# Differences of neighbouring keys for the first softmax: made in the adjacency layout and fetched from HBM

## The edit

The subtraction leaves the softmax. While the adjacency steps are laid out, SyncE loads the keys of 832 edge places and two neighbours to each of 128 partitions, VectorE subtracts neighbours (833 columns, to bf16) right after it has released the gathers of the search, and SyncE keeps the 106497 differences in HBM. In the softmax one transfer fetches them to 128 partitions of 6657 bf16 columns (for every head again), and the 13 pieces of the keys are fetched behind it on the same queue. The scans wait for the differences and the turned logits only; the wait for the keys and the four small operations that read them stand behind the scans.

```diff
--- before.py
+++ after.py
@@ -955,6 +955,9 @@
                   for k in ("dst",)}
     with ExitStack() as ctx:
         first_i = B.sb(ctx, "first_i", [P, 1], I32)
+        run_keys = B.sb(ctx, "run_keys", [P, STEPS + 2])
+        resets = B.sb(ctx, "resets_of_rows", [P, STEPS + 1], BF16)
+        keyed, reset_made, reset_kept = (B.count("adj_" + n) for n in ("keyed", "resets", "resets_kept"))
         first = B.sb(ctx, "first", [P, 1])
         ones = B.sb(ctx, "a_ones", [P, P])
         diag = B.sb(ctx, "diag", [P, A_COLS, P])
@@ -981,7 +984,13 @@
             @block.sync
             def _(eng):
                 eng.dma_start(first_i[:, :], table_rows["dst"][:, 0:1], allow_slow_non_contiguous=True).then_inc(dma.sem, 16)
+                eng.dma_start(run_keys[:, :], bass.AP(tensor=B.keys.tensor, offset=0, ap=[[STEPS, P], [1, STEPS + 2]])).then_inc(keyed.sem, 16)
                 eng.wait_ge(dma.sem, dma.at(16))
+                eng.wait_ge(reset_made.sem, reset_made.at(1))
+                eng.dma_start(B.resets[0:P * STEPS].rearrange("(p s) -> p s", p=P), resets[:, 0:STEPS]).then_inc(reset_kept.sem, 16)
+                eng.dma_start(B.resets[P * STEPS:P * STEPS + 1].rearrange("(p s) -> p s", p=1), resets[P - 1:P, STEPS:STEPS + 1]
+                              ).then_inc(reset_kept.sem, 16)
+                eng.wait_ge(reset_kept.sem, reset_kept.at(32))
 
             @block.gpsimd
             def _(eng):
@@ -1017,6 +1026,8 @@
                 link(eng.tensor_scalar(row_f[:, :], row_f[:, :], -1.0, 0.0, ALU.add, ALU.max))
                 link(eng.tensor_copy(row_i[:, :], row_f[:, :]))
                 link(eng.tensor_scalar(row_f[:, :], row_f[:, :], float(EDGES_PER_ROW), None, ALU.mult))
+                eng.wait_ge(keyed.sem, keyed.at(16))
+                eng.tensor_tensor(resets[:, :], run_keys[:, 1:STEPS + 2], run_keys[:, 0:STEPS + 1], ALU.subtract).then_inc(reset_made.sem, 1)
                 for c in range(TARGETS):
                     eng.wait_ge(found[c].sem, found[c].at(16))
                     link(eng.tensor_scalar(junk[:, :], hay[:, c, :], target[:, c:c + 1], 0.0, ALU.is_lt, ALU.add,
@@ -1049,6 +1060,9 @@
         po.advance(1)
         pe.advance(2)
         dma.advance(16)
+        keyed.advance(16)
+        reset_made.advance(1)
+        reset_kept.advance(32)
         for c in found:
             c.advance(16)
 
@@ -2497,26 +2511,21 @@
         carry_row = B.sb(ctx, "carry_row", [1, 2 * R])
         carry = B.sb(ctx, "carry", [R, 2])
         stage = B.sb(ctx, "stage", [P, 2, batch * R])
-        pe, act, ve, dma, staged, early, apart = (
-            B.count("seg_" + n) for n in ("pe", "act", "ve", "dma", "staged", "early", "apart"))
+        pe, act, ve, dma, staged = (B.count("seg_" + n) for n in ("pe", "act", "ve", "dma", "staged"))
         pieces = [(lo, L + 2 if lo + 1024 > L else lo + 512) for lo in range(0, L, 512)]
-        EARLY = (len(pieces) + 1) // 2
-        split = EARLY * 512 - 1
+        reset_in = B.count("seg_reset_in")
         lg = logits[:, 0:STEPS * heads].rearrange("p (s t h) -> p t h s", s=slices, h=heads)
         ex = extra[:, :].rearrange("p (s t c) -> p t c s", s=slices, c=EXTRA)
-        chain_n = 15
+        chain_n = 14
         ops = 1
         with nc.Block() as block:
             @block.sync
             def _(eng):
+                eng.dma_start(reset[:, :], bass.AP(tensor=B.resets.tensor, offset=0, ap=[[0, heads], [L, slices], [1, L + 1]])
+                              ).then_inc(reset_in.sem, 16)
                 for c, (lo, hi) in enumerate(pieces):
                     eng.dma_start(key[:, lo:hi], bass.AP(tensor=keys, offset=lo, ap=[[0, heads], [L, slices], [1, hi - lo]])
-                                  ).then_inc((early if c < EARLY else dma).sem, 16)
-
-            @block.gpsimd
-            def _(eng):
-                eng.wait_ge(early.sem, early.at(16 * EARLY))
-                eng.tensor_tensor(reset[:, 0:split], key[:, 1:split + 1], key[:, 0:split], ALU.subtract).then_inc(apart.sem, 1)
+                                  ).then_inc(dma.sem, 16)
 
             @block.tensor
             def _(eng):
@@ -2529,12 +2538,12 @@
                         ins = eng.transpose(B.ps[0:R, at:at + P],
                                             stage[:, j % 2, m * R:(m + 1) * R], B.ident[:, :])
                     ins.then_inc(pe.sem, 1)
-                eng.wait_ge(ve.sem, ve.at(4))
+                eng.wait_ge(ve.sem, ve.at(3))
                 eng.wait_ge(act.sem, act.at(n_batch))
                 for c in range(4):
                     ins = eng.transpose(B.ps[0:1, c * 128:c * 128 + R], ends[:, c:c + 1], B.ident[0:R, 0:R])
                 ins.then_inc(pe.sem, 1)
-                eng.wait_ge(ve.sem, ve.at(12))
+                eng.wait_ge(ve.sem, ve.at(11))
                 for c in range(2):
                     ins = eng.transpose(B.ps[0:R, 512 + c:512 + c + 1], carry_row[:, c * R:(c + 1) * R],
                                         B.ident[0:1, 0:1])
@@ -2580,18 +2589,16 @@
                         eng.wait_ge(pe.sem, pe.at(j - 1))
                     eng.tensor_copy(stage[:, j % 2, :].rearrange("p (t h s) -> p t h s", t=batch, h=heads),
                                     lg[:, j * batch:(j + 1) * batch, :, :]).then_inc(staged.sem, 1)
-                eng.wait_ge(early.sem, early.at(16 * EARLY))
-                eng.wait_ge(dma.sem, dma.at(16 * (len(pieces) - EARLY)))
-                link(eng.tensor_tensor(reset[:, split:L + 1], key[:, split + 1:L + 2], key[:, split:L + 1], ALU.subtract))
-                eng.wait_ge(apart.sem, apart.at(1))
+                eng.wait_ge(act.sem, act.at(n_batch))
+                eng.wait_ge(reset_in.sem, reset_in.at(16))
+                link(eng.tensor_tensor_scan(fw[:, :], reset[:, 0:L], lt[:, :], -BIG, ALU.add, ALU.max))
+                link(eng.tensor_tensor_scan(backwards(lt[:, :]), backwards(reset[:, 1:L + 1]), backwards(fw[:, :]),
+                                            -BIG, ALU.add, ALU.max))
+                eng.wait_ge(dma.sem, dma.at(16 * len(pieces)))
                 eng.tensor_tensor(ends[:, 2:3], key[:, L:L + 1], key[:, 1:2], ALU.subtract)
                 eng.tensor_copy(ends[:, 3:4], reset[:, 0:1])
                 eng.tensor_scalar(end_keys[:, 0:1], key[:, 1:2], -1.0, None, ALU.mult)
                 eng.tensor_copy(end_keys[:, 1:2], key[:, L:L + 1])
-                eng.wait_ge(act.sem, act.at(n_batch))
-                link(eng.tensor_tensor_scan(fw[:, :], reset[:, 0:L], lt[:, :], -BIG, ALU.add, ALU.max))
-                link(eng.tensor_tensor_scan(backwards(lt[:, :]), backwards(reset[:, 1:L + 1]), backwards(fw[:, :]),
-                                            -BIG, ALU.add, ALU.max))
                 eng.tensor_copy(ends[:, 0:1], fw[:, L - 1:L])
                 link(eng.tensor_copy(ends[:, 1:2], lt[:, 0:1]))
                 eng.wait_ge(pe.sem, pe.at(n_batch + 1))
@@ -2626,9 +2633,8 @@
         pe.advance(2 * n_batch + 2)
         act.advance(2 * n_batch + 2)
         ve.advance(chain_n + n_batch * ops)
-        dma.advance(16 * (len(pieces) - EARLY))
-        early.advance(16 * EARLY)
-        apart.advance(1)
+        reset_in.advance(16)
+        dma.advance(16 * len(pieces))
         staged.advance(n_batch)
 
 
@@ -3059,6 +3065,7 @@
         B.spool = B.dram("spool", [STEP_GROUPS * P, WIDE])
         B.local_rows = B.dram("local_rows", [STEPS_PAD * P], BF16)
         B.adj = B.dram("adj", [BLOCKS * P, A_WIDE])
+        B.resets = B.dram("resets", [P * STEPS + 1], BF16)
         B.masks = B.dram("masks", [STEPS, MASK_WIDE])
         B.row_masks = B.dram("row_masks", [PORTIONS, ROW_WIDE])
         B.maxima = B.dram("maxima", [P * STEPS, 8])
```

## The computation

```python
scores = jnp.sum(Q[tgt] * K[src], axis=-1) / math.sqrt(DK)
smax = jax.ops.segment_max(scores, tgt, num_segments=n)
sexp = jnp.exp(scores - smax[tgt])
ssum = jax.ops.segment_sum(sexp, tgt, num_segments=n)
alpha = sexp / (ssum[tgt] + 1e-16)
messages = alpha[:, :, None] * V[src]
...
```

## Where the time went without the edit

| what | value |
|---|---|
| median of 3 runs | 5993.08 us (5987.95 to 6163.51) |
| profiled execution, its own time | 6002.97 us |
| its span in the trace | 6001.2 us |
| busy PE / DVE / ACT / POOL | 4177.3 / 4335.3 / 2693.3 / 3716.4 us |
| POOL indirect DMA of the later layers (L1759) | 2519.4 us busy, 2496 issues |
| the two scans of the first softmax (L2592, L2593) | 14.01 and 14.02 us |

### Its profile

The page is one execution under the profiler, slowest core; times in us unless marked ns, Lnnn a source line. Parts: engine busy times, 40 slices in busy tenths (PEclk is TensorE's granted clock), DMA queues, the critical chain, the costliest instruction groups (busy, mean ns, idle before and its releaser), DMA issues. The chain is left out here.

```text
span 6001.2 us, 111484 instructions
## 1 busy us (share of the span) xinstructions
PE 4177.3 (70%) x22034; PEld 3497.3 (58%) x22035; DVE 4335.3 (72%) x10830; ACT 2693.3 (45%) x6544; POOL 3716.4 (62%) x3882
## 2 busy tenths in 40 slices
PE   2577777747988985676676567777675677777649
PEld 2466666646764554666666556666664566666634
DVE  5888888877774137777777687777777777777764
ACT  0455555536542002545455535555554345454551
POOL 2777777744540007777777477777774777777730
PEclk7899999888999996667677666666666666666769
DMA  3577777753554743333333233333331333333317
GB/s 83 164 207 217 211 218 208 218 146 116 149 161 122 273 155 96 89 86 89 86 89 87 52 85 92 85 91 89 86 89 45 86 81 82 81 82 81 86 38 261
DMA packets 491373, 729.33 MB, mean 122 GB/s; under 512 B 79995, under 2 KB 309969, under 8 KB 491022
## 3 DMA queue, kind: packets, MB, share of 16 engines
q0 software_dynamic: 123968, 282.81, 19.5%
q1 hardware_dynamic: 239888, 354.30, 19.0%
q10 hardware_dynamic: 127166, 88.94, 4.8%
HBM read 601.60 MB, written 124.16 MB: 121 GB/s over the span
## 5 line engine op out<-in xcount | busy, mean ns | idle before, releaser
L1759 POOL DMA_INDIRECT rows<-scratch_gat,index x2496 | 2519.4, 1009 | 1388.5 <-issue 739.5
L2082 PE MATMUL sums<-xr,hot_t 128*128 x5016 | 1034.7, 373 | 268.0 <-DVE z L2002 228.6
L2082 PEld LDWEIGHTS sums<-xr,hot_t 128*128 128x128 f32 x5016 | 919.8, 275 | 322.2 <-issue 303.9
L2136 PE MATMUL sums<-mix,vhot 128*128 128x128 f32 x4992 | 1082.2, 385 | 0.9 <-issue 0.2
L922 POOL DMA_INDIRECT rows<-scratch_kv,index_ring x832 | 838.9, 1008 | 260.7 <-issue 250.5
L2136 PEld LDWEIGHTS sums<-mix,vhot 128*128 128x128 f32 x4992 | 949.1, 283 | 39.2 <-issue 0.2
L1832 ACT ACTIVATE moved_sums<-sums x624 | 372.6, 597 | 1143.0 <-PE sums L2136 1082.8
L2002 DVE TENSOR_TENSOR z<-sums,rows 128x512 f32<-128x512 f32 x624 | 428.4, 686 | 545.9 <-DMA rows<-scratch_gat,index 492.1
L1822 ACT ACTIVATE vhot<-iota,edge_local 128x128 f32<-128x128 f32 x2496 | 788.6, 390 | 0.0
L1356 PE MATMUL sums<-at_hot,lo_hot 128*128 128x200 f32 x2496 | 570.4, 377 | 3.8
L1988 DVE TENSOR_TENSOR mix<-rows,alpha 128x256 f32<-128x256 f32 x1248 | 471.8, 419 | 66.2 <-PE sums L2136 21.7
(11 more groups left out here) (511 smaller groups left out, 5751.7 us busy)
## 6 DMA issues: line engine op xcount, KB each, us to landing
piece<-scratch_adj SPq DMA_DIRECT2D x90, 1280.0 KB, 6.3
local_ring<-scratch_local_rows SPq DMA_DIRECT2D x159, 512.0 KB
scratch_spool<-rows ACTq DMA_DIRECT2D x208, 256.0 KB
vals<-scratch_spool SPq DMA_DIRECT2D x208, 256.0 KB, 2.6
scratch_adj<-stage SPq DMA_DIRECT2D x25, 1600.0 KB
rows<-scratch_gat,index POOLq DMA_INDIRECT x2496
local_ring<-scratch_local_rows ACTq DMA_DIRECT2D x53, 512.0 KB
mask<-scratch_masks SPq DMA_DIRECT2D x234, 80.1 KB
```

What stands on the lines that cost most here:

```text
L1759: eng.indirect_dma_start(rows[:, slot, q, k * LINE:(k + 1) * LINE], None, table, bass.IndirectOffsetOnAxis(ap=index[:, slot, s:s + 1], axis=0)
L2082: ins = eng.matmul(B.ps[:, at + k * D:at + (k + 1) * D], hot_t[:, slot, k * P:(k + 1) * P], queries[:, bass.ds(at_block, D)], start=True, ...
L2136: ins = eng.matmul(B.ps[:, bass.ds(of_block * D, D)], hot[:, v % MIXES, k * P:(k + 1) * P], mix[:, v % MIXES, k * D:(k + 1) * D], start=Fa ...
```

## Expected

The keys' fetch was taken to bound the first softmax's start; the scan would start 16 to 18.7 us earlier, the layout work fit into idle time, gathers wait up to 1 us: net 5993 - 16 = 5977 us, range 5967 to 5991.

## On the chip

Run time went down by 0.58%.

| | before | changed |
|---|---|---|
| median of 6 runs each | 5990.8 us | 6039.43 us |
| lowest | 5985.09 us | 5948.08 us |
| ratio changed / before | | 0.9942, 95% interval 0.9923 to 0.9962 |

The ratio says 35 us less (23 to 46).

A forecast was written before the change was run, and what follows sets the result against it.

The forecast's parts named there:

- The removed GpSimd work has no price: First softmax: GpSimd's half of the subtraction ended at 1314.17 us, before the last keys at 1319.66; its removal got no term.
- The differences land 9.6 to 15.2 us after they are asked for: Softmax fetch: 1.70 MB asked for from 1291.86 us lands between about 1301.5 and 1307.1; scan 16 to 18.7 us earlier.
- the 3.3 us allowed: Start of the softmax fetch: about 3.3 us pass before data flows, taken from the keys' first seven pieces.
- with the engines full: Fast case of the softmax fetch: the differences take 6.3 us, against 11.9 us at the keys' 143 GB/s, busy share 0.53.
- The keys, fetched behind the differences, cost nothing: Softmax: 3.41 MB of keys land near 1331 us, before the second scan ends at 1333 to 1336; no wait.
- Making the differences fits into the layout: Adjacency layout: about 0.9 us of subtraction fits into VectorE's 3.84 us idle; load and store may delay gathers up to 1 us.
- Rows cut into 512-byte pieces, the way to the other side: Softmax fetch at 36 GB/s: differences land about 1343 us, scan 20 us later, 6013 us; slower by over 2%: chance 0.01.

## Looking back

### Why the prediction was right about the direction and wrong about the size

The main cause of the measured outcome, 35 us less (ratio 0.9942; 0.9926 when repeated), is not the fetch of ready-made differences. It is that the change removes GpSimd's one subtraction of f32 from f32 into bf16 from the program. With it the 2496 indirect DMA issues of the GATv2 gathers take 956 to 958 ns in the median, without it 945 or 946 ns, in all eleven traces taken, and these passes are bound by those issues: the three last 3583 us (mean of five traces with it) or 3557 us (mean of six without), 26 us, as much as the 2496 issues are shorter in all (2516.4 and 2490.5 us). Taking only that subtraction off GpSimd and giving it to VectorE, in the kernel before, made the kernel faster by 0.43% (0.9957, 0.9937 to 0.9976), though its softmax stage grew by 4 us; with the whole change and that subtraction put back beside it, off the path, the passes took 3583.0 us again. The other part is the softmax stage, 97.0 to 85.0 us, 12 us. What runs ahead of the softmax was shorter too, by 1 to 5 us: it began at 1290.0 and 1291.9 us before, at 1287.0 and 1288.9 changed. 12 + 26 and these few make 39 to 43 us, beside the measured 35 (23 to 46) and, repeated, 44 (31 to 57). The forecast of 16 us was all for the softmax stage.

- **The removed GpSimd work has no price (wrong, the step that failed).** The prediction saw that GpSimd's half of the subtraction was over 5 us before VectorE's began and gave its removal nothing. In time it was indeed off the path; but the sum had terms for the softmax and the layout alone, and no term for what an instruction does to others of its engine far away. The runs showed 26 us in its place. Why its presence makes issues longer, even those 55 us into the program and over 1200 us before it runs, no run here tells; shown is that the subtraction does it at one column and 0.20 us as at 3583 (956 ns), and that a memset in its place doesn't (945 ns).
- **The differences land 9.6 to 15.2 us after they are asked for (too short).** Their last row was in after 17.6 us and the scan began after 18.85, so it came 12.6 us sooner instead of 16 to 18.7. The start-up was smaller than the 3.3 us allowed (the first row moved 1.5 us after the stage began), but the rate was 107 GB/s, under both rates of the sum: 143, at which the keys had moved at a DMA share of 0.53, and 270, which is that rate with the engines full. The step from a DMA share of 0.53 to "with the engines full" was wrong: the share stayed at 0.50, as 128 rows of 1.06 us each in 16.1 us are about 8 at a time. Read as 128 rows on one level, at another distance, as many bytes went at 315 GB/s and a share of 0.85. The Trainium skill, "DMA: Bandwidth & Descriptors", section "Why a DMA increments its semaphore by 16 and not by 1", says that a DMA runs on the largest number of engines, at most 16, that divides the slowest dimension of both its access patterns, and its section "Rules for kernel authors" adds that a leading broadcast of fewer than 16 copies holds a DMA to at most that many engines. By that rule, the trace agrees: the leading level is the 8 heads, and the share was 0.50. And a row of 13314 bytes took 1.06 us (12.6 GB/s) where the 2048-byte rows of the keys took 0.12 us (17 GB/s), so the rate of the keys' pieces didn't hold for the long rows either; why is open.
- **The keys, fetched behind the differences, cost nothing (right).** The last was in at 1330.2 us, the second scan ended at 1333.9.
- **Making the differences fits into the layout (right).** With the differences made and kept but the old softmax, the ratio was 1.0001 (0.9985 to 1.0017), the layout 82.8 us instead of 82.2, and the forecast 0.9 us of subtraction was 1.09.
- **Rows cut into 512-byte pieces, the way to the other side (not so).** They went whole, 128 of 13314 bytes.

### What to carry to other kernels

When an instruction is removed, its price isn't only its place on the path: compare, from traces of both kernels, the duration of the same instructions in stages that were not touched, since about 10 ns on each of 2496 issues outweighed the 12 us of the stage that was changed. Where GpSimd's indirect DMA issues bound later passes, try giving a lone subtraction on GpSimd to VectorE even if that makes its own stage longer. A fetch that copies its source to many partitions should not have a small broadcast as its outermost level; here a DMA share that stayed near 0.5 with nothing else running was the sign of it.

### What the runs showed of the hardware that was not expected

- The program decides how long a GpSimd indirect DMA issue takes: 945 or 956 to 958 ns in the median of the 2496 gathers of the GATv2 passes, by whether a subtraction of two f32 operands into bf16 is in GpSimd's program (in all kernels that had it, it stood in the softmax). Other GpSimd subtractions, with a bf16 operand, are in the value pass of all these kernels and don't make the difference. In the 832 gathers of the attention pass the median differs less, 947 to 949 ns or 953 to 957.
- A GpSimd subtraction did not get on beside a VectorE scan: started 0.2 us into a scan that reads two tensors in on-chip memory, it took 19.77 us instead of 6.16, while the scan kept its 14.03 us. The Trainium skill, "SBUF — State Buffer", section "SBUF: two separate sides", calls the pair of ports that the two engines share an exclusive lock, not a split of bandwidth: a VectorE operation with two inputs in that memory, against a GpSimd operation that reads it, holds the pair for the whole instruction if it starts first. The trace agrees: 13.8 us beside the scan and 5.95 behind it make 19.8. The kernel before avoided this without showing it, as its GpSimd half ran while VectorE waited for keys.
- 128 rows of 13314 bytes: 107 GB/s as 8 heads times 16 slices, 315 GB/s as one level of 128. On one level each row also took 0.52 us instead of 1.06, and why is open.
